# Turning the gated product to token order with VectorE's 32x32 blocks and 16 SBUF-to-SBUF DMAs, in place of eight TensorE transposes

## The diff under test

VectorE writes `rk` as turned 32x32 blocks into a new tile `rk_cut`. SyncE then starts 16 DMAs, each of 32 partitions by 256 elements (1 KB a row), that move the blocks to their partitions in `rk_tok`. In the next step VectorE sums `x1` from the residual and `rk_tok`, both in SBUF. TensorE no longer turns `rk`, and its next turn, that of `z2`, waits for the copy of the turned `z3` in `misc` to be done, no longer for `x1`.

```diff
+BLOCKS = P // 32
+CUT = UNIT // BLOCKS
...
+        rk_cut = sb("rk_blocks", [P, UNIT])
+        rk_tok = sb("rk_token_blocks", [P, UNIT])
...
@@ SyncE, end of step i
                 load_x(at(i, 5))
+                if real(i):
+                    wait(sp, rk_blocked, i)
+                    for cj in range(BLOCKS):
+                        for ti in range(BLOCKS):
+                            sp.dma_start(rk_tok[ti * 32:(ti + 1) * 32, cj * CUT:(cj + 1) * CUT],
+                                         rk_cut[cj * 32:(cj + 1) * 32, ti * CUT:(ti + 1) * CUT]
+                                         ).then_inc(rk_loaded[i[0] % 2], 16)
@@ VectorE, start of step i, after z2 of unit i+1
-                    wait(dve, rk_turned, b)
+                    wait_dma(dve, rk_loaded[b[0] % 2], b, 2, BLOCKS * BLOCKS)
                     wait_dma(dve, x1_stored[b[0] % 2], at(b, -2), 2)
                     for h in range(2):
-                        tt(flat(half(x1[:, b[0] % 2, :, :], h)), flat(half(res[:, b[0] % 2, :, :], h)),
-                           ms[:, h * HALF:(h + 1) * HALF], ALU.add).then_inc(x1_ready, 1)
+                        tt(blocks(half(x1[:, b[0] % 2, :, :], h)), blocks(half(res[:, b[0] % 2, :, :], h)),
+                           half(rk_tok[:, :].rearrange("p (j g s) -> p g j s", j=BLOCKS, s=32), h), ALU.add).then_inc(x1_ready, 1)
@@ VectorE, late in step i
-                    wait(dve, rk_turned, at(i, -1))
                     stt(out=rk, in0=gate_r, scalar=1.0, in1=kv[:, :], op0=ALU.add,
                         op1=ALU.mult).then_inc(rk_ready, 1)
...
                     stats(2, t1, lambda k: wait(dve, t1_ready, f, 2, k), (1, 0))
+                if real(i):
+                    wait(dve, rk_ready, i)
+                    wait_dma(dve, rk_loaded[(i[0] - 1) % 2], at(i, -1), 2, BLOCKS * BLOCKS)
+                    nc.vector.transpose(rk_cut[:, :].rearrange("p (t g s) -> p g t s", t=BLOCKS, s=32),
+                                        rk.rearrange("p (g t r) -> p g t r", t=BLOCKS, r=32)).then_inc(rk_blocked, 1)
                 if real(c):
                     nc.vector.max_index(...)
@@ TensorE
-                if real(b):
-                    wait(pe, rk_ready, b)
-                    turn_all(lambda g: rk[:, g * P:(g + 1) * P], rk_turned, (tn_ready, c), (t1_ready, at(f, -1)))
...
-                    turn_all(lambda g: z2[:, g, :], z2_turned, (x1_ready, b), (t1_ready, at(f, -1)))
+                    turn_all(lambda g: z2[:, g, :], z2_turned, (tn_ready, c), (t1_ready, at(f, -1)), (recep_ready, at(i, -1)), (lg_ready, at(c, -1)))
```

More of the change, by code:

```diff
@@ L195, in metaformer_kernel @@
         sq_done = sem("sq_done")
-        rk_ready, rk_turned, x1_ready = sem("rk_ready"), sem("rk_turned"), sem("x1_ready")
+        rk_ready, rk_blocked, x1_ready = sem("rk_ready"), sem("rk_blocked"), sem("x1_ready")
+        rk_loaded = [sem("rk_loaded0"), sem("rk_loaded1")]
         z3_turned, tn_ready = sem("z3_turned"), sem("tn_ready")
@@ L226, in wait, with wait_dma @@
                 eng.wait_ge(s, v)
-        def wait_dma(eng, s, u, n):
-            v = 16 * (u[0] // n + 1)
+        def wait_dma(eng, s, u, n, each=1):
+            v = 16 * each * (u[0] // n + 1)
             if u[1] is not None:
-                eng.wait_ge(s, u[1] * (16 * UNROLL // n) + v)
+                eng.wait_ge(s, u[1] * (16 * each * UNROLL // n) + v)
             elif v > 0:
@@ L593, in half, with blocks @@
             def half(t, h):
-                return t[:, h * (GROUPS // 2):(h + 1) * (GROUPS // 2), :]
+                return t[:, h * (GROUPS // 2):(h + 1) * (GROUPS // 2)]
+            def blocks(t):
+                return t.rearrange("p g (j s) -> p g j s", s=32)
             def stats(n, src, source_ready=None, halves=(0, 1)):
@@ L854, in wait_first @@
                             wait(pe, s, u, 2, 2 - h)
-                        elif s in (x1_ready, y2_lo_ready):
+                        elif s is y2_lo_ready:
                             wait(pe, s, u, 2, h + 1)
@@ L931, in step @@
                     wait(pe, tn_ready, c)
-                    wait_first(0, (y1_ready, f), (y2_lo_ready, e), (x1_ready, b))
+                    wait_first(0, (y1_ready, f), (y2_lo_ready, e), (tn_ready, c))
                     for h in range(2):
@@ L939, in step @@
                     value(i, 3, (1,))
-                    wait_first(1, (y1_ready, f), (y2_lo_ready, e), (x1_ready, b))
+                    wait_first(1, (y1_ready, f), (y2_lo_ready, e), (tn_ready, c))
                     project(ms, i, HID, False, (1,)).then_inc(recep_done, 1)
```

## What the kernel has to compute

```python
def _block(x, ...):                      # 4 images of 128 channels, 128*128 tokens
    t = _ln(x.reshape(b, c, h * w).transpose(0, 2, 1), ln0_g, ln0_b)
    y1 = _ln(t, ln1_g, ln1_b)
    t = t + einsum('btc,oc->bto', sigmoid(y1) * y1, W_out)
    y2 = _ln(t, ln2_g, ln2_b)
    wht = einsum('btc,oc->bto', y2, W_whiten)
    k = square(relu(einsum('btc,hc->bth', wht, W_key)))
    kv = einsum('bth,ch->btc', k, W_value)
    r = sigmoid(einsum('btc,oc->bto', wht, W_recep))
    return (t + r * kv).transpose(0, 2, 1).reshape(b, c, h, w)

x = x + _block(_ln_c(x)) + (the same on the transposed image)   # x1
# then per image: gate logits, softmax over tokens, the 8 best tokens of each
# of 64 experts gathered, two expert layers, weighted scatter-add to x1
```

## Where the time went without the edit

| | |
|---|---|
| measured time | 1492.86 us |
| the profiled execution's own time, and its span | 1493.45 us, 1491.7 us |
| TensorE busy | 1394.5 us (93%) |
| VectorE busy | 1200.5 us (80%) |
| ScalarE busy | 1195.5 us (80%) |
| GpSimd busy | 1131.0 us (76%) |
| DMA queue of SyncE, share of 16 engines | 18.0% |
| TensorE / VectorE busy from 600 to 1000 us | 399.44 / 344.96 us |
| a step in the loop, from one silu product on VectorE (L618) to the next | 700.14 to 720.50: 20.36 us |

### One profiled run, no edit

One profiled execution on the slowest core, in us unless ns is written; L12 is line 12 of the kernel. 1 busy time (PEld: TensorE's weight loads), 2 busy tenths in 40 slices (PEclk: granted clock), 3 DMA queues, 4 the chain that ended last, 5 costly groups with the idle time before them and its releaser, 6 DMA issues.

```text
span 1491.7 us, 23842 instructions
## 1 busy us (share of the span) xinstructions
PE 1394.5 (93%) x7064; PEld 940.9 (63%) x7064; DVE 1200.5 (80%) x2610; ACT 1195.5 (80%) x1715; POOL 1131.0 (76%) x1012
## 2 busy tenths in 40 slices
PE   3799999999999999999999999999999999994692
PEld 2566666666666666666667666667666667662361
DVE  4798888888888888888888888888888888776551
ACT  3689888899888899888899888899888898873220
POOL 5788888888888888888888888888888888624204
PEclk9999999999999999999999999999999999996797
DMA  2141111111111111111111111111111111005670
GB/s 84 45 196 58 57 44 56 50 49 56 56 42 56 45 53 56 56 42 56 44 57 57 54 44 56 42 56 56 51 48 56 42 56 57 26 18 213 259 318 28
DMA packets 24252, 104.36 MB, mean 70 GB/s; under 512 B 3089, under 2 KB 3089, under 8 KB 19985
## 3 DMA queue, kind: packets, MB, share of 16 engines
q1 hardware_dynamic: 23184, 101.72, 18.0%
q0 software_dynamic: 1024, 2.10, 0.5%
HBM read 69.21 MB, written 34.60 MB: 70 GB/s over the span
## 4 chain that ended last, share of the span: by engine, by line
PE 90%; DVE 3%; POOL 2%; ACT 2%; issue 1%; DMA 1%; SPq 0%; DVEq 0%; POOLq 0%; ACTq 0%
PE kv L891 29%; PE key L876 23%; PE misc L866 15%; PE misc L954 8%; PE misc L876 6%; PE misc L935 5%; PE key L1018 1%; PE misc L1018 1%; PE kv L994 1%; POOL out_dram L438 1%; DVE work L609 1%; POOL rstd L336 1%; PE key L1008 1%; DVE stats L602 1%; POOL x_tok L419 0%
## 5 line engine op out<-in xcount | busy, mean ns | idle before, releaser
L891 PE MATMUL kv<-hidden,constants 128*128 128x512 f32 x1024 | 498.2, 599 | 1.2 <-ACT hidden L455 1.2
L336 POOL TENSOR_TENSOR rstd<-var,minus_half 128x8 f32<-128x8 f32 x256 | 423.6, 1655 | 15.0
L450 ACT ACTIVATE hidden<-key,bias_key_recep 128x1024 f32<-128x1024 f32 x256 | 283.2, 1106 | 50.3 <-PE key L876 50.3
L455 ACT ACTIVATE hidden<-hidden 128x1024 f32<-128x1024 f32 x256 | 271.4, 1060 | 8.1
L891 PEld LDWEIGHTS kv<-hidden,constants 128*128 128x128 f32 x1024 | 175.8, 189 | 160.5 <-issue 113.5
L866 PEld LDWEIGHTS misc<-ident,work 128*128 128x128 f32 x1536 | 176.7, 141 | 96.6 <-issue 67.0
L357 POOL TENSOR_TENSOR work<-work,g_b_twice 128x1024 f32<-128x1024 f32 x64 | 201.7, 3152 | 32.0 <-DVE work L692 31.9
L332 POOL TENSOR_TENSOR var<-stats,eps_of_sums 128x8 f32<-128x8 f32 x256 | 79.8, 312 | 190.1 <-DVE stats L602 181.7
L876 PE MATMUL key<-y_chan_hi,w_key_recep_hi 128*128 128x512 f32 x512 | 218.0, 426 | 0.0
L459 ACT ACTIVATE z_tok<-t_tok,shift,rstd 128x128 f32<-128x128 f32 x512 | 208.9, 479 | 10.6 <-POOL shift L339 10.6
L866 PE MATMUL misc<-ident,work 128*128 128x128 f32 x1536 | 201.7, 274 | 14.0 <-DVE work L609 10.4
(11 more groups left out here) (162 smaller groups left out, 2103.3 us busy)
## 6 DMA issues: line engine op xcount, KB each, us to landing
x_tok<-x_dram SPq DMA_DIRECT2D x64, 512.0 KB, 3.2
out_dram<-x_tok SPq DMA_DIRECT2D x64, 512.0 KB, 2.7
expert_weights<-wff_dram SPq DMA_DIRECT2D x16, 1024.0 KB, 9.1
work<-wff_dram SPq DMA_DIRECT2D x8, 1024.0 KB, 12.0
hidden<-wff_dram SPq DMA_DIRECT2D x4, 1024.0 KB, 9.0
x_tok<-wff_dram SPq DMA_DIRECT2D x4, 1024.0 KB, 9.9
constants<-cst_dram SPq DMA_DIRECT2D x1, 1026.5 KB, 5.7
x_tok<-out_dram,rows POOLq DMA_INDIRECT x16, 2.5
```

Of the source, the lines that this page charges most:

```text
L336: tt(out=rs, in0=var, in1=g_half[:, :], op=ALU.pow).then_inc(s, 1)
L450: nc.scalar.activation(hid[:, ch, :], kps[ch % 2][:, :], ACT.Relu, bias=bias_kr[:, ch:ch + 1]).then_inc(relu_done, 1)
L455: nc.scalar.activation(hid[:, ch, :], hid[:, ch, :], ACT.Square).then_inc(sq_done, 1)
L891: last = mm(kv[:, h * HALF:(h + 1) * HALF], col("w_value")[:, ch * P:(ch + 1) * P], hid[:, ch, h * HALF:(h + 1) * HALF], start=(ch == 0), ...
```

## Forecast, written ahead of the run

TensorE was taken to bound the kernel at 20.36 us a step; adding 1.3 for the pass and 3.5 of waiting, less 1.4 swallowed, gave about 23.7 us, and over 64 steps 1695 us, range 1580 to 1790 us.

## On the chip

Change in run time: +39.1%.

The changed kernel took 2077.28 us (median of 4 runs, 2074.96 to 2080.02) against 1492.86 us: 1.391 times the time before, 95% interval 1.389 to 1.393. The profiled execution has a span of 2078.1 us. The direction was forecast; the size was not, the range ended at 1790 us.

What follows compares the result with a forecast made beforehand.

Steps and rivals of the forecast that it cites:

- TensorE gets 0.88 us a step back, and it is not seen: TensorE's loop: dropping one group of eight turns saves about 0.88 us a step, hidden because TensorE waits for y2's low part.
- The pass on VectorE costs 1.3 us: VectorE: the added 128x1024 pass over SBUF takes 1.3 us a step, read from the nearest row.
- VectorE has 3.9 us of work to cover the transfer: Before the sum of x1: index search, z0 and z2 give VectorE about 3.9 us of other work to hide the transfer.
- its own wait of 1.4 us ahead of y2's low part is swallowed: VectorE: its 1.4 us wait before y2's low part, 91.7 us in total, disappears into the new wait before x1.
- A start takes 0.30 to 0.38 us, so the transfer takes 7 to 8 us, and VectorE waits 3.5 us a step for it: One queue: 16 serial starts take 4.8 to 6 us, the last lands some 2 us later; VectorE stands 3 to 4 us.
- And nothing else of note: Whole step: the wait before x1 swallows the 1.4 us wait ahead of y2's low part and nothing else of note.
- The sum itself: Step time: 20.36 + 1.3 + 3.5 - 1.4 = about 23.7 us; 64 steps at 3.2 us more, about 205 us: 1695 us.
- The way to the other side: Starts holding the queue some 0.06 us: no VectorE wait, freed TensorE slots show, about 1460 us; faster by over 0.2%: 0.10.

## Afterwards

### Why the prediction was wrong: the starts from SBUF to SBUF were sized by those that touch HBM, and the clock was not in the sum

The main cause of the 584 us: each step moves the blocks with 16 DMAs that one queue starts one after another, and VectorE, which works in a fixed order, stands in front of the sum of x1 until the last has landed, for 493.7 us in all. With the transfer left out the kernel took 1535.64 us, so 542 of the 584 us hang on it. A quarter of the bytes in as many starts left the time at 2070.34 us, so it is the number of starts and not the bytes that counts here. With the same bytes in 4 starts VectorE's wait fell from 493.7 to 34.1 us.

The forecast was 1695 us. The mechanism that it named (serial starts on one queue, with VectorE waiting for the last) is the one that the runs show, but the wait was sized at less than half, and a second cost was put at nothing. Its steps:

- **TensorE gets 0.88 us a step back, and it is not seen.** Right in that it is not seen; its size was not measured alone. After the change TensorE waits 439.7 us for the low part of y2 (what is left of the normalised y2 after its rounded high part), which VectorE computes behind x1.
- **The pass on VectorE costs 1.3 us.** Right: 1.23 us each, 78.9 us in all.
- **VectorE has 3.9 us of work to cover the transfer, and its own wait of 1.4 us ahead of y2's low part is swallowed.** Right: 3.8 us of cover, and that wait fell from 91.7 to 4.5 us.
- **A start takes 0.30 to 0.38 us, so the transfer takes 7 to 8 us, and VectorE waits 3.5 us a step for it.** Wrong, and this is the term that failed first. A start took 0.59 us, 0.63 from one to the next; the last of 16 begins 9.4 us after the first and lands 1.8 us later, and the sum comes 11.4 us after the pass. VectorE's wait was 7.7 us a step (493.7 us in 64), 4.2 more than forecast, or 270 us. The estimate was taken from a start of a store to HBM (0.35 us), with the thought that shorter rows could only make it shorter. The runs show 0.59 to 0.60 us from SBUF to SBUF whatever the shape (32 partitions by 256 B, 1 KB or 4 KB, 128 by 256 B), and 0.32 to 0.35 us with one end in HBM for transfers of 128 and 512 KB (32 partitions, and 128).
- **"And nothing else of note."** Wrong, the second term. TensorE stands still for some 6.9 us a step, and its granted clock then was 0.50 for over 3 us (the level of 1.2 GHz). The turns of z1 (the normalised input of the first product) took 1.94 us there, 1.04 before, and VectorE waited for the silu and the logits behind them: 20.1 us became 55.0, and 8.9 became 82.3. With the gap filled with 6 us of products that nobody uses, and the transfer untouched, the clock stayed at 1.00, the two waits fell to 12.9 and 3.3 us, and the kernel took 1959.49 us: the low clock costs about 118 us of the 584. The Trainium skill, TensorE: Matmul & The Clock Gate (What's actually happening), describes a clock with these two levels that is released by activity; the 0.50 after the gap and the 1.00 with the filler agree. VectorE's wait for r also grew, from 39.4 to 54.9 us, and the filler left it at 55.0, so that part is not the clock, and its cause stays open.
- **The sum itself.** It was added up a little wrong: 20.36 + 1.3 + 3.5 - 1.4 is 3.4 us more a step, not 3.2, and 64 such steps give 1710 us, not 1695. Either lies far below the 2077.28 us measured.

On VectorE the whole loss can be added up from its measured groups: 78.9 us for the pass, 493.2 more in front of x1, 87.2 less in front of y2's low part, and 123.8 more for the silu, the logits and r. That makes 609 us; other waits and operations took 22 us less, and the span grew by 586 us.

**The way to the other side** (starts so short that VectorE never waits, 1460 us) was wrong by more than the starts. With no transfer at all the kernel took 1535.64 us, 2.8% above the one before. What was overlooked is that x1 now reads both operands from SBUF, where one came from PSUM. With the transfer left out, GpSimd's multiplication of z0 (the normalised input of the first LayerNorm) overlaps this sum and took 4.43 us in place of 3.21; z0 also comes later, behind the new pass, and VectorE's wait for GpSimd's result t0 came to 130.7 us. What each of the two costs was not separated. With 4 starts the same meeting hit the other engine: the sum took 2.44 us a half, and 0.69 once GpSimd was made to wait for it, and that one wait took the time from 1811.13 to 1593.26 us. The Trainium skill, SBUF — State Buffer (SBUF: two separate sides), states that VectorE, with two inputs in SBUF, and a GpSimd operation that reads SBUF exclude each other at a shared pair of ports for a whole instruction. These rows agree: each time one engine's operation grew by about the time of the other's that fell into it. The trace of the kernel before already held such a meeting, with VectorE's scaling of z2 (the normalised input of the second LayerNorm), which has both operands in SBUF:

```profile
710.47 1.21 DVE L609 TENSOR_TENSOR work<-t_tok,rstd 128x1024 f32<-128x1024 f32 x1
710.71 3.22 POOL L357 TENSOR_TENSOR work<-work,g_b_twice 128x1024 f32<-128x1024 f32 x1 [0.55 <-DVE work L692]
```

0.97 us of the one fall into the other, and GpSimd's 3.22 us is 0.88 above its fastest of 64 (2.34 us); the sum of x1, which ran beside it too but read PSUM, added nothing to it. In the changed kernel itself the meeting with x1 costs nothing visible (0.69 us a half), because by then VectorE's long wait has let GpSimd finish.

What stays open: why a start with both ends in SBUF holds the queue for 0.25 us longer. The runs show that it does, not what it does in that time. A transfer that puts each block in its right place with 4 starts was not run, so 1593.26 us is what the timing of such a one would be like, not a result of this change. Nor was it tried to share the 16 starts between the queues of two engines.

### What to carry to other kernels

Price a transfer that is cut into many DMAs by the start-to-start time of its own kind on the queue, times their number, plus one landing (here 0.63 us and 1.8 us); the bytes may hardly count. Then hold that against the work that the waiting engine has to do meanwhile, and if it comes out longer, ask next what the gap does to TensorE's clock. When an operand moves from PSUM to SBUF, look up which GpSimd operations run beside the instruction that reads it, and if they meet, try to order them: in the variant with 4 starts an added wait was worth 218 us, part of it TensorE's clock coming back (0.921 to 0.977).

### What the runs showed of the hardware that was not expected

- A DMA start on SyncE's queue took 0.59 to 0.60 us with both ends in SBUF, whatever the rows' length and the number of partitions, and 0.32 to 0.35 us with one end in HBM for 128 and 512 KB. The kernel before also has starts of 1024 KB loads from HBM, at medians of 0.38 to 0.43 us.
- 16 queued DMAs of 32 KB each land a median of 1.8 us after their own start, so they do not pile up behind each other: in the 10 us of starts the DMA engines are mostly idle (share 0.21 from 703.0 to 706.7 us, a stretch that lies wholly inside them).
- An x1 half of 128x512 with two SBUF operands took 0.69 us alone and a median of 2.44 us beside GpSimd's scaling and adding.
- A filler of 6 us on TensorE, whose results nobody used, made a kernel with a 7 us gap a step 118 us faster.
